# First head of the second attention: its keys in other tiles, its maxima inside the first attention's last two units

### What is the reference?

```python
# x: (2, 1024, 128) float32
h = layernorm(x) * (1 + ca) + sa
x = x + ga * attention1(h)        # 16 heads of 64, one shared key and value head, no mask
h = layernorm(x) * (1 + cb) + sb
x = x + gb * ffn(h)

def ffn(x):                       # a decoder layer
    q, k, v = rope(rmsnorm(x) @ wqkv.T)          # 16 query heads, 4 key heads, 8 wide
    scores = where(causal, q @ k.T * 8 ** -0.5, min)
    x = x + softmax(scores) @ v @ wo.T
    h = rmsnorm(x)
    w = top2(softmax(h @ gate_w.T))              # 8 experts
    return x + sum_e w[:, e] * (silu(h @ w1[e].T) * (h @ w3[e].T)) @ w2[e].T
```

### What was edited?

Key group tiles of the second attention (`KT`) are given other places, so that those of batch 0 come free of the first attention earlier; keys and queries are stacked and turned in units 26 to 30. All 38 maxima of head 0 go into units 30 and 31, the places that `LEADS` lists. What stood between the attentions is gone from there: the last unit's denominators go into head 0's step 1, its normalization into step 2, the output projection's first half behind step 4 and its second half behind step 5. Head 0 finds only head 1's maxima, shared out as in the other heads, and its first five steps use the two MX banks alone. Its weights of steps 2 and 3 go to another part of `AT`. Four of the eight weight splittings on DVE move from head 7 into the first four experts, since half of `QHL` is held by batch 1's keys until then.

```diff
-FIRST = (7, 7, 7, 6, 4, 4, 3, 6, 6, 5, 5, 5)
+
+
+LEADS = {30: ((1, 2, 1), (2, 2, 1), (2, 2, 1), (2, 2, 1)), 31: ((2, 2, 1), (2, 2, 1), (2, 2, 1), (2, 2, 0))}
+LEAD_TURNS = {(30, 0, 0): [("qa", 0, 1)], (31, 0, 1): [("qb", 0, 0)], (31, 3, 0): [("qa", 1, 0)]}
...
+FRONT |= {28: ("qa", 0), 29: ("kt", 0), 30: ("kt", 1)}
...
-BESIDE = {(0, 0): [("out_b", 3, 0)], (0, 1): [("qkv", 4, 0)], (0, 2): [("qa", 1, 0)], (0, 3): [("qb", 0, 1)],
-          (0, 5): [("qa", 1, 1)], (0, 7): [("qb", 1, 0)], (0, 8): [("qkv", 5, 0)], (0, 9): [("qa", 2, 0)],
+BESIDE = {(0, 5): [("out_b", 3, 0)], (0, 7): [("qkv", 4, 0)], (0, 9): [("qkv", 5, 0)],
...
-STACK = {(0, 0): (1, 0), (0, 4): (1, 1), (0, 8): (2, 0)}
-JOIN = {(0, 3): (0, 1), (0, 6): (1, 0), (0, 11): (1, 1)}
-for J in range(1, HEADS - 1):
+STACK, JOIN = {}, {}
+for J in range(HEADS - 1):
...
-    if J == 0:
-        own = sum(FIRST[:4])
-        first = sum(FIRST[:step])
-        return pieces(0, EARLY + first, EARLY + first + FIRST[step]) if step < 4 else pieces(1, first - own, first - own + FIRST[step])
     first = sum(SHARE[:step])
     return pieces(J + 1, first, first + SHARE[step]) if J + 1 < HEADS else []
 
 
+def lead(U, m, at):
+
+    if U not in LEADS:
+        return []
+    every = [((V, i, j), n) for V in LEADS for i, some in enumerate(LEADS[V]) for j, n in enumerate(some)]
+    first = sum(n for place, n in every if place < (U, m, at))
+    return pieces(0, first, first + LEADS[U][m][at])
...
 def ring():
 
+
     where, k = {}, 0
+    for U in LEADS:
+        for m in range(STEPS // 2):
+            for at in range(3):
+                for use in [piece[0] for piece in lead(U, m, at)] + LEAD_TURNS.get((U, m, at), []):
+                    where[use] = k % 2
+                    k += 1
+    k = k % 2
     for J in range(HEADS):
         for step in range(FSTEPS):
             for use in [piece[0] for piece in maxima_beside(J, step)] + BESIDE.get((J, step), []):
-                where[use] = k % 3
+                where[use] = k % (3 if J or step > 4 else 2)
...
-        KT = [[QHL[:, 2 * g:2 * g + 2, :].rearrange("p a q -> p (a q)") for g in range(NG)],
-              [x[:, :] for x in (KK[0], KK[1], KL[0], KL[1])]]
+        KT = [[KK[b][:, :], KL[b][:, :]] + [QHL[:, i:i + 2, :].rearrange("p a q -> p (a q)") for i in (2 * b, 2 * b + 4)]
+              for b in range(B)]
...
-        W13H = QHL
+        W13H = [QHL[:, i, :] for i in (0, 1, 4, 5, 2, 3, 6, 7)]
...
+        PX0 = {2: AT[:, 0, NG:2 * NG, :], 3: AT[:, 0, 0:NG, :]}
...
+                if kind == "qa":
+                    q_turned(0, n, XP[:, :])
+                if kind == "kt":
+                    act.wait_ge(s["ktz"], 2)
+                    act.wait_ge(s["kT"], n + 1)
+                    keys_turned(0, n, XP[:, :])
+                if U == 30:
+                    q_turned(0, 1, bank(("qa", 0, 1)))
                 exps(U, 2)
                 exps(U, 3)
-                if U == UNITS - 1:
-                    act.wait_ge(s["kT"], 2)
-                    act.wait_ge(s["ktz"], 2)
-                    keys_turned(0, 0, MX[:, 0, :])
+                if U == 31:
+                    q_with_max(0, 0, bank(("qb", 0, 0)))
...
-            act.wait_ge(s["ktz"], 4)
-            keys_turned(0, 1, MX[:, 1, :])
-            inverse(UNITS - 1)
-            q_turned(0, 0, MX[:, 0, :])
-            out_a(3)
-            q_turned(0, 1, MX[:, 1, :])
-            q_with_max(0, 0, MX[:, 0, :])
...
+                    if (J, step) == (0, 1):
+                        inverse(UNITS - 1)
+                    if (J, step) == (0, 4):
+                        out_a(3)
...
+                    reduce_pieces(lead(U, k // 2, 0) if k % 2 == 0 else lead(U, k // 2, 1) + lead(U, k // 2, 2))
...
+                    if (U, k) in ((20, 2), (21, 2)):
+                        dve.wait_ge(s["main"], PER * STEPS)
+                        dve.memset(KT[0][U - 20].bitcast(F32), 0.0).then_inc(s["ktz"], 1)
+                    if (U, k) == (26, 7):
+                        stack_q(0, 0)
...
-            dve.wait_ge(s["main"], UNITS * STEPS)
-            for i in (3, 7):
-                dve.memset(QHL[:, i, :].bitcast(F32), 0.0).then_inc(s["ktz"], 1)
-            dve.wait_ge(s["ktz"], 4)
-            dve.wait_ge(s["kT"], 2)
-            keys_turned(0, 1, MX[:, 1, :])
-            reduce_pieces(pieces(0, 0, EARLY))
-            newton_begin(last)
-            newton_end(last)
-            normalize(last)
-            stack_max(0, 0)
+            stack_max(0, 1)
+
+            def split(e):
+
+                link(dve.tensor_copy(W13H[e], W13T[:, e, :]))
+                tt(W13L[:, e, :], W13T[:, e, :], W13H[e].bitcast(F32), ALU.subtract).then_inc(s["wl"], 1)
...
+                    if (J, step) == (0, 2):
+                        newton_begin(last)
                     reduce_pieces(maxima_beside(J, step))
+                    if (J, step) == (0, 2):
+                        newton_end(last)
+                        normalize(last)
...
-                    if J == HEADS - 1 and step < E:
+                    if J == HEADS - 1 and step in (0, 2, 4, 6):
                         if step == 0:
                             dve.wait_ge(s["rawld"], 32)
-                        link(dve.tensor_copy(W13H[:, step, :], W13T[:, step, :]))
-                        tt(W13L[:, step, :], W13T[:, step, :], W13H[:, step, :].bitcast(F32), ALU.subtract).then_inc(s["wl"], 1)
+                        split(step // 2)
...
+                if x < 4 and t == 2:
+                    if x == 0:
+                        dve.wait_ge(s["main2"], HEADS * ST2)
+                    split(4 + x)
...
-            pe.wait_ge(s["norm"], last)
-            denominators(last)
-            pe.wait_ge(s["kTa"], 2)
-            pe.wait_ge(s["kTd"], 2)
-            pe.wait_ge(s["tri"], 1)
-            max_pieces(pieces(0, 0, EARLY))
-            pe.wait_ge(s["norm"], UNITS)
-            out_part(3, 0)
-            pe.wait_ge(s["m2red"], EARLY)
-            turn_q(0, 1, MX[:, 1, :])
-            turn_q_with_max(0, 0, MX[:, 0, :])
-            pe.wait_ge(s["qta"], 2)
-            pe.wait_ge(s["qtb"], 1)
...
+            def ahead(U, m, at):
+
+                max_pieces(lead(U, m, at))
+                for event in LEAD_TURNS.get((U, m, at), []):
+                    claim(event)
+                    beside(*event)
...
+                    ahead(U, m, 0)
...
+                    if (J, step) == (0, 1):
+                        pe.wait_ge(s["norm"], last)
+                        denominators(last)
+                    if (J, step) == (0, 4):
+                        pe.wait_ge(s["norm"], UNITS)
+                        out_part(3, 0)
```

More of the change, by code:

```diff
@@ L63 @@
     BESIDE[J, 6] = [("out", J, 0)]
+    BESIDE[J, 0] = [("qb", J, 1)]
     if J:
-        BESIDE[J, 0] = [("qb", J, 1)]
         BESIDE[J, 3] = [("out", J - 1, 1)]
[L67 to L71, removed]
+    if J + 1 < HEADS:
+        BESIDE[J, 2] = [("qa", J + 1, 1)]
+        BESIDE[J, 4] = [("qb", J + 1, 0)]
+    if J + 2 < HEADS:
+        BESIDE[J, 8] = [("qa", J + 2, 0)]
 LATER = {(0, 1): [("aot", 1, 0)], (0, 3): [("wo2", 1, 0)], (1, 1): [("aot", 1, 1)], (1, 3): [("wo2", 1, 1)],
          (3, 1): [("h4", 1, 0)], (3, 3): [("h4", 1, 1)], (4, 1): [("router", 1, 0)]}
-STACK = {(0, 0): (1, 0), (0, 4): (1, 1), (0, 8): (2, 0)}
-JOIN = {(0, 3): (0, 1), (0, 6): (1, 0), (0, 11): (1, 1)}
-for J in range(1, HEADS - 1):
+STACK, JOIN = {}, {}
+for J in range(HEADS - 1):
     STACK[J, 1] = (J + 1, 1)
@@ L293, in bank, with weights_of @@
             return XP[:, :] if i == 2 else MX[:, i, :]
+        def weights_of(J, step):
+            return PX0[step] if J == 0 and step in PX0 else PX[step % 4]
         def half_of(part):
@@ L449, in _ @@
                         if (J, pvi) == (0, 3):
+                            pool.wait_ge(s["main"], UNITS * STEPS)
+                            for x in KT[1]:
+                                pool.memset(x.bitcast(F32), 0.0).then_inc(s["kz1"], 1)
+                        if (J, pvi) == (0, 8):
                             rope_sum(4)
@@ L460, in _ @@
                             newton(10, HALF, False)
+                        if (J, pvi) == (1, 8):
+                            pool.wait_ge(s["pv2"], 3)
+                            pool.memset(late[:, 3, :], 0.0).then_inc(s["ksz"], 1)
                         if (J, pvi) == (1, 11):
@@ L628, in _ @@
                 exps(U, 7)
+                if U == 31:
+                    q_turned(1, 0, bank(("qa", 1, 0)))
                 if U + 3 < UNITS:
@@ L698, in _ @@
                             act.wait_ge(s["pv2"], J * PV2 + step - 3)
+                        if J == 0 and step < 2:
+                            act.wait_ge(s["pv"], UNITS * STEPS - 2 + 2 * step)
+                            act.wait_ge(s["sum"], UNITS * ADDS - 2 + 2 * step)
                         if J == 0 and step == 2:
+                            act.wait_ge(s["opb"], 3)
```

(191 more changed lines are left out.)

17 lines of the change are left out of this document (7 added, 10 removed).

### What does the profiler show before the change?

How to read it: one execution, slowest core, us unless ns; L and a number is a source line. 1 busy time by engine, 2 the same in 40 slices (tenths; PEclk the granted TensorE clock), 3 DMA queues, 4 the chain that set the end, 5 groups by cost and what they waited for, 6 DMA issues and landing times.

```text
span 1231.2 us, 18329 instructions
## 1 busy us (share of the span) xinstructions
PE 1162.8 (94%) x6824; PEld 667.6 (54%) x6824; DVE 775.6 (63%) x1386; ACT 602.6 (49%) x874; POOL 623.3 (51%) x457
## 2 busy tenths in 40 slices
PE   5899999999999999999999978899999998999997
PEld 3444544445444454544544434556656654688886
DVE  6666666566656566665566545777776776256655
ACT  2255555444655445654456522466666656443221
POOL 1388887777988778977789951122221112100000
PEclk9699999999999999999999969999999999999999
DMA  6000000000000000000000000000000000000000
GB/s 195 1 1 1 1 1 1 1 1 2 1 1 1 1 2 1 2 1 1 1 1 1 1 1 1 1 1 2 1 1 1 2 1 1 1 1 1 18 1 18
DMA packets 9336, 8.36 MB, mean 7 GB/s; under 512 B 3104, under 2 KB 8736, under 8 KB 8992
## 3 DMA queue, kind: packets, MB, share of 16 engines
q1 hardware_dynamic: 9248, 7.19, 1.9%
HBM read 6.01 MB, written 1.05 MB: 6 GB/s over the span
## 4 chain that ended last, share of the span: by engine, by line
PE 83%; DVE 6%; issue 5%; POOL 3%; ACT 3%; DMA 0%; SPq 0%; ACTq 0%; DVEq 0%; POOLq 0%
PE SC L1333 18%; PE PV L1344 18%; PE MX L1307 6%; PE PV L1575 6%; PE SC L1601 5%; PE MX L1650 5%; POOL TS L433 3%; PE MX L1427 3%; PE XP L1290 3%; PE XP L1351 3%; PE SC L1638 2%; PE SC L1640 2%; PE SC L1639 2%; PE XP L1223 2%; DVE M L954 2%
## 5 line engine op out<-in xcount | busy, mean ns | idle before, releaser
L433 POOL TENSOR_TENSOR TS<-TS,P 128x1024 f32<-128x1024 f32 x192 | 457.1, 2381 | 83.1 <-ACT P L543 61.7
L874 DVE TENSOR_REDUCE MC<-MX 128x2 f32<-128x1024 f32 x246 | 301.3, 1225 | 166.9 <-PE MX L1307 163.4
L543 ACT ACTIVATE P<-SC 128x1024 f32<-128x1024 f32 x256 | 249.2, 1023 | 201.6 <-PE SC L1333 198.9
L1344 PE MATMUL PV<-P,V 128*64 128x512 f32 x1024 | 246.4, 602 | 0.0
L1333 PE MATMUL SC<-QHL,KK 64*128 64x512 f32 x1024 | 165.3, 400 | 0.0
L447 POOL TENSOR_SCALAR_AFFINE_SELECT P<-P 128x256 f32<-128x256 f32 x64 | 26.4, 412 | 215.0 <-ACT P L701 215.0
L1344 PEld LDWEIGHTS PV<-P,V 128*64 128x64 f32 x1024 | 64.8, 136 | 118.3 <-issue 90.5
L701 ACT ACTIVATE P<-SC 128x1024 f32<-128x1024 f32 (+1 forms) x96 | 88.4, 953 | 67.9 <-PE SC L1601 67.7
L1333 PEld LDWEIGHTS SC<-QHL,KK 64*128 64x128 f32 x1024 | 94.3, 186 | 42.6 <-issue 24.8
L1307 PE MATMUL MX<-KK,QHL 64*128 64x512 f32 x492 | 112.6, 453 | 4.4 <-DVE MC L874 3.5
L430 POOL TENSOR_TENSOR TS<-P 128x1024 f32<-128x1024 f32 x32 | 75.8, 2368 | 68.1 <-ACT P L543 68.1
(11 more groups left out here) (280 smaller groups left out, 1703.4 us busy)
## 6 DMA issues: line engine op xcount, KB each, us to landing
W13T<-in_L_ffn_w SPq DMA_DIRECT2D x1, 2048.0 KB, 8.2
X<-in_L_attn_x SPq DMA_DIRECT2D x2, 512.0 KB, 6.0
W2T<-in_L_ffn_w SPq DMA_DIRECT2D x1, 1024.0 KB, 9.9
MWB<-MR SPq DMA_DIRECT2D x64, 2.0 KB
out<-AT SPq DMA_DIRECT2D x4, 256.0 KB, 2.4
wqs<-in_L_attn_Wq SPq DMA_DIRECT2D x1, 512.0 KB, 4.0
wos<-in_L_attn_Wo SPq DMA_DIRECT2D x1, 512.0 KB, 6.2
AT<-in_L_wmod SPq DMA_DIRECT2D x1, 384.0 KB, 4.6
```

Source lines behind the costliest of these rows:

```text
L433: pool.tensor_tensor(TS[:, U % 2, :], TS[:, U % 2, :], buf1(kt), ALU.add).then_inc(s["sum"], 1)
L543: act.activation(buf1(kt), SCW[:, kt % 2, :], ACT.Exp, scale=DK ** -0.5).then_inc(s["exp"], 1)
L874: dve.tensor_reduce(MC[:, i % 2, :, i // 2], place(T, i), AX_X, ALU.max).then_inc(s["mred"], 1)
L1344: ins = mm(PV[64 * h:64 * h + 64, :], V1[b][:, kt, :], buf1(kt)[:, h * CH:(h + 1) * CH], start=(kt == 0), stop=(kt == NT - 1))
```

### How fast was the old version?

| what | value |
| --- | --- |
| time, median of 3 (lowest, highest) | 1234.05 us (1232.66, 1236.12) |
| time of the profiled execution / its span | 1232.93 / 1231.2 us |
| busy share of the span: PE, DVE, ACT, POOL | 94%, 63%, 49%, 51% |
| PE busy and granted clock, 680 to 700 us | 19.04 of 20 us, 1.00 |
| PE busy and granted clock, 715 to 720 us | 2.63 of 5 us, 1.00 |
| PE busy and granted clock, 725 to 730 us | 4.39 of 5 us, 0.50 |
| PE busy and granted clock, 735 to 740 us | 3.06 of 5 us, 0.50 |
| PE busy and granted clock, 770 to 780 us | 8.05 of 10 us, 1.00 |
| PE busy and granted clock, 1100 to 1150 us | 49.86 of 50 us, 0.93 |

### What did the forecast say?

POOL's additions were taken to bound units 30 and 31 (34 us), then a serial PE-DVE seam (24 us), then a long head 0. Terms -24, +14 and -10.5 gave about -21 us from 1234: 1213 us, range 1206 to 1222.

### What happened to the run time?

Faster: a run takes 1.5% less time than it did.

The kernel after takes 1215.01 us (median of 4 runs, 1213.65 to 1215.38), the kernel before 1234.03 us (median of 4 runs). The ratio is 0.9846, with a 95% interval from 0.9825 to 0.9866: 19.0 us less. The profiled execution took 1215.38 us and has a span of 1213.6 us, against 1232.93 us and 1231.2 us.

The account below looks back on a forecast made before the run.

Parts of the forecast that it names:

- a seam taken away: Between the last unit and head 0's first scores, the serial PE and DVE stretch from 720.6 to 744.5 us goes: -24 us.
- a shorter head 0: Head 0 with the half of head 1 takes 70.5 us instead of 81: -10.5 us.
- longer last units: Units 30 and 31, with 38 maxima beside 16 steps on PE, take 48 us instead of POOL's 34: +14 us.
- the extras of head 0: Head 0's projection 7.5 us, denominators 1, batch 0's remaining preparation 5, normalization waits 2: 15.5 us on top of 55.
- plain pairs of steps: In units 30 and 31, a pair of steps without maxima costs 3.9 us, so eight cost 31 us.
- price of a piece: In units 30 and 31, each of the 38 maxima pieces costs an estimated 0.32 us.
- The clock: Between the attentions, the loss from the granted clock of 0.50 is inside the seam's 24 us.
- The moved splitting of expert weights: Weight splittings moved into the experts cost about what head 7 gives back.
- The strongest way to the other side: In units 30 and 31, pieces stall at two banks, 1.2 us each, head 0 stays long: 1257 us; slower: 0.02.

### Why was the prediction right?

The kernel went from 1234.03 to 1215.01 us. Forecast were 1213 us and a range of 1206 to 1222 us, by a seam taken away (-24 us), a shorter head 0 (-10.5 us) and longer last units (+14 us): -21 us. The measured time lies in the range, and the mechanism is the one forecast, but the terms were mis-sized. In the two traces the stretches concerned give -14.8 us, 6 us less than forecast; another 3.0 us are the experts' stage, whose clock dipped in the trace before and not in the one after, which the change did not cause.

That the forecast came within 2 us of the measured time is in part luck. The last units took 8.6 us more than forecast, the two units before them 3.9 us more, and the stretch behind gave 6.8 us more: these offset one another in part, and of the 5.7 us that are left over the 3.0 us of the experts meet about half.

**The main cause.** The kernel is faster because head 0's 38 row maxima stand beside the first attention's last two units instead of between the attentions and in head 0. With the maxima put back (11 pieces between the attentions, 27 in head 0), together with the turns of queries that follow their order, and the keys' places, the normalization and the splittings left as changed, the kernel took 1234.56 us, ratio 1.0005 (0.9984 to 1.0025) to the kernel before: without that move nothing of the 19 us is left. In the two units it was DVE that had room, busy for 18.8 of 35.3 us before and for 6.3 of 34.7 us in the kernel with the maxima put back, and PE had steady work behind which a piece's reduction of 0.7 us and its hand-overs pass. PE itself had little room: it was busy for 33.3 of 35.3 us before, so the pieces cost their full time on PE there, and the two units grew by 22.6 us. Behind the units the same pieces stood where little hid their hand-overs and reductions, and where PE's clock was 0.50 for 20 us. Between the marks of unit 29 and of head 1 the kernel took 143.0 us before and 124.3 us after.

**The stretch behind the units: forecast -34.5 us (seam -24, head 0 -10.5), measured -41.3 us.** From unit 31's copied sums to head 1's first ones it was 107.7 us and became 66.4 us. The direction and the reason were right, the term was too small by 7 us. 3 us of that are the marks, since the forecast began its seam at POOL's last addition, 720.6 us, and not at the copy at 717.7 us. The other 4 us are the extras of head 0 (projection, denominators, preparation, waits): estimated at 15.5 us on top of 55 us for one and a half plain heads, they fit in 11 us.

**The last two units: forecast +14 us, from 34 to 48, measured +22.6 us, from 35.3 to 57.9.** This was the largest miss. The 48 us were a sum of PE's work alone: plain pairs of steps, 38 pieces at 0.32 us, 5 us of turns and denominators. The sum had PE never stop. Its price of a piece was nearly right: between the marks the chain of waits has 13.4 us of pieces, 0.35 us each, for 12 us forecast. The chain of one pair, from scores to scores, where pieces are dear:

```profile
700.49 2.07 PE SC L1392 x16
702.55 0.66 PE MX L1483 x2
703.22 1.01 PE PV L1403 x4
704.22 0.43 PE MX L1483
704.65 1.01 PE PV L1403 x4
705.66 0.82 PE MX L1483 x5
706.49 0.28 PE MX L1486
706.76 2.05 PE SC L1392 x16
```

It took 6.27 us, five pieces of it 2.2 us, 0.44 us each; other pairs without a stop took 5.4 us (denominators taken off) to 6.0 us, for 5.4 us forecast. What the sum lacked are stops of PE and the clock behind them: PE stood for 5.9 us in the two units (busy 52.05 of 57.92 us), and the granted clock was 0.94 in the mean. 3.1 us of the stops were for DVE, which a copy beside a POOL addition held up. With the stacking of head 1's first queries moved a little later, so that its copy no longer met a POOL addition, that stop was 0.56 us and the two units took 52.9 us. Of the 5.0 us, 3.5 us came from there; 1.5 us came from the clock, which in that trace did not fall behind another stop. This other stop, of 1.95 us, is for ACT's normalization of a later stage at 712 us. It stood in the kernel before too (2.0 us, at 699 us), where POOL's additions set the pace; now it counts, and in the kernel after the clock is at 0.66 behind it. No run removed that one.

**Units 28 and 29: forecast 0, measured +3.9 us.** The turns of keys and queries that were moved into them, with stacking and clearing on DVE, lengthened them from 38.4 to 42.2 us. The prediction left this out, though PE was busy for all of the 38.4 us before. The run with the maxima put back has the same 42.2 us, so it is not the maxima. The trace has 1.2 us of it in the products of two turns and 1.9 us in three stops of PE for DVE; two of these, 1.3 us together, come behind casts that took 1.79 us (at 652.79 us) and 2.42 us (at 675.02 us) beside POOL's additions.

**The clock: forecast to go with the seam, as a part of its 24 us.** It does, and it is a part of the gain and not the whole. From unit 27's copy to head 1's, with 870 products in both kernels, PE was busy for 159.9 us before and 154.1 us after, 5.8 us less; the other 9.0 us of the 14.8 are idle time. With 46 extra products that kept PE at full clock between the attentions, and nothing moved, the kernel before took 1229.26 us, 4 to 5 us less. With the maxima put back and PE kept busy in the same way, the clock stood at 1.00 from 725 to 745 us and the kernel still took 1233.62 us. How much a full clock throughout would have given there stays open, as the extra products cost time themselves and the clock fell for 12 us behind them. The Trainium skill, page "TensorE: Matmul & The Clock Gate", section "What's actually happening", says that the throttled state is the default and that activity releases it; the trace agrees where products were added (1.00 for 0.50).

**The normalization inside head 0.** With it alone put back between the attentions the kernel took 1221.89 us, 7 us above the kernel after. With the maxima back, the way from unit 31's copy to head 1's is 106.9 us with the normalization inside head 0, and 107.7 us in the kernel before, with the normalization outside; with PE kept busy between the attentions in either, it is 103.3 and 104.5 us. So the move is worth 6 to 7 us once the maxima are out of the seam, and about 1 us while they are in it: the shares do not add.

**The moved splitting of expert weights: forecast even.** It was: two traces with four splittings in the experts have 170.1 us for them, and a trace with none there (before, PE kept busy) has 169.8 us. Head 7, which lost four of them, took as long as before: 25.1 and 25.0 us from head 6's last copy to its own.

**The strongest way to the other side** was that two banks and a busy DVE hold PE, 1.2 us a piece. A piece cost 0.35 us of PE in the mean, and of the 5.9 us of stops all but about 1.3 us came from the held-up copy (2.6 us, which went when it was moved) and from ACT's normalization (1.95 us), not from the banks.

### What carries over to other kernels?

Before moving work off a serial stretch, look for a stage where the second engine of each hand-over is idle and the first has steady work: there a piece costs its issue time (0.35 us in the mean here), while beside a busy DVE, or alone, it costs its reduction too. Take PE's room in that stage from its busy time and not from the engine that sets the pace: here it was 2 us, and the move paid only because the pieces cost still more where they had stood. Then price the new place with its waits: a stop of PE for ACT that POOL's additions had covered, and copies held up by these additions, made most of the largest miss. And undo one part at a time: a part that is worth 7 us after the others are made can be worth about 1 us without them.

### What did the runs show of the hardware?

In the stretches read here a copy on DVE from SBUF to SBUF that begins while a POOL addition runs ends with the addition. The cast of 128 x 128 elements (L971) took 0.22 us at its median and 2.42 us in unit 31, where it ended within 0.1 us of POOL's addition; in the kernel before the same cast took 1.88 us at 692.90 us and 0.21 us at 695.19 us. The Trainium skill, page "SBUF — State Buffer", section "SBUF: two separate sides", says that the port pair shared by the two engines is an exclusive lock, held for a whole instruction, and that a two-port DVE operation blocks behind a GpSimd one; the trace agrees, with 2.42 us for 0.22.

The granted clock also fell with PE fully busy: in the kernel before it was 0.80 from 1100 to 1110 us, with PE busy 10.00 of 10 us (1.00 up to 1105 us, 0.50 from 1106 to 1109 us), and the experts of one and the same code took 170.1 us without such a dip and 173.4 us with one. Why it fell there, no run here shows. It is enough to hide 3 us of a change in a single trace.

Behind one and the same stop of PE the clock fell in one execution and not in another. After the stop of 1.95 us for ACT at the start of unit 31 it was 0.66 from 715 to 720 us in the kernel after, and 1.00 in the kernel that stacks later; the 16 products of scores there took 3.32 and 2.04 us. A comparison of two single traces can hold such a chance of 1.3 us.

The clock did not come back while the serial pieces went on: with the maxima put back it stayed at about 0.50 for 35 us, with PE busy for 3.8 to 4.9 of every 5 us.
